# Decoder with two layers: the light and heavy attention heads computed in pairs, and the heavy heads placed between other stages

**Profiler page.** The page is one execution under the profiler, slowest core; times in us unless marked ns, Lnnn a source line. Parts: engine busy times, 40 slices in busy tenths (PEclk is TensorE's granted clock), DMA queues, the critical chain, the costliest instruction groups (busy, mean ns, idle before and its releaser), DMA issues. The chain is left out here.

```text
span 2292.6 us, 32928 instructions
## 1 busy us (share of the span) xinstructions
PE 2005.8 (87%) x12772; PEld 851.7 (37%) x12772; DVE 1317.0 (57%) x2673; ACT 884.2 (39%) x1492; POOL 831.1 (36%) x970
## 2 busy tenths in 40 slices
PE   7988777899998998979888887778999989989798
PEld 2223445444332333325523224454443323323255
DVE  5554685466666565634545446844666665656354
ACT  2554434243433443432125444332434334434321
POOL 3320321144345664660013202211443456646600
PEclk7799879899999999989958798798999999999899
DMA  3000000100001000000030000001000010000000
GB/s 110 1 1 1 1 1 1 44 1 1 1 1 56 1 1 1 1 1 1 9 113 1 1 1 1 1 1 44 1 1 1 1 56 1 1 1 1 1 1 10
DMA packets 24399, 27.02 MB, mean 12 GB/s; under 512 B 2885, under 2 KB 20398, under 8 KB 23726
## 3 DMA queue, kind: packets, MB, share of 16 engines
q1 hardware_dynamic: 24238, 24.83, 3.5%
HBM read 23.77 MB, written 1.05 MB: 11 GB/s over the span
## 5 line engine op out<-in xcount | busy, mean ns | idle before, releaser
L1874 DVE TENSOR_REDUCE peaks<-psum 128x2 f32<-128x1024 f32 (+3 forms) x320 | 308.3, 973 | 301.0 <-PE psum L1305 193.9
L1530 ACT ACTIVATE arena<-psum 128x1024 f32<-128x1024 f32 (+2 forms) x288 | 280.9, 975 | 290.9 <-PE psum L1335 290.8
L1354 PE MATMUL psum<-arena,v_arena 128*64 128x512 f32 (+4 forms) x1280 | 301.7, 558 | 0.4
L1886 DVE RECIPROCAL hx<-psum 128x512 f32<-128x512 f32 x64 | 214.9, 3358 | 114.6 <-PE psum L1368 114.6
L1330 PE MATMUL psum<-qk 64*128 64x512 f16 (+4 forms) x1920 | 236.4, 353 | 32.3 <-DVE qk L1864 10.4
L2202 POOL TENSOR_TENSOR arena<-arena 128x1024 f32<-128x1024 f32 x96 | 225.5, 2349 | 67.4 <-ACT arena L1530 63.4
L2211 POOL TENSOR_TENSOR o_arena<-o_arena,hx 128x512 f32<-128x512 f32 x64 | 81.2, 1268 | 435.1 <-DVE hx L1886 435.1
L1819 DVE TENSOR_REDUCE peaks<-psum 128x4 f32<-128x616 f32 (+2 forms) x160 | 150.3, 947 | 126.6 <-PE psum L983 65.0
L1305 PE MATMUL psum<-qk 64*128 64x512 f16 (+4 forms) x2304 | 213.3, 305 | 10.8 <-DVE qk L1864 7.9
L2166 POOL TENSOR_SCALAR arena<-arena,rden 128x128 f32<-128x128 f32 (+1 forms) x160 | 84.0, 526 | 308.1 <-DVE rden L1912 307.9
L2140 POOL TENSOR_TENSOR rstd<-ve,neg_half 128x4 f32<-128x4 f32 x40 | 40.6, 1016 | 349.5 <-DVE ve L1730 342.7
(11 more groups left out here) (301 smaller groups left out, 3443.3 us busy)
## 6 DMA issues: line engine op xcount, KB each, us to landing
w_b<-in_w_e SPq DMA_DIRECT2D x4, 1024.0 KB, 7.1
w_b<-in_w_qkv SPq DMA_DIRECT2D x2, 1536.0 KB, 9.1
w_a<-in_w_kv SPq DMA_DIRECT2D x2, 1024.0 KB, 6.0
x_t<-in_x_t SPq DMA_DIRECT2D x4, 256.0 KB, 3.1
x<-in_x SPq DMA_DIRECT2D x4, 256.0 KB
w_a<-in_w_kvl SPq DMA_DIRECT2D x2, 512.0 KB, 4.4
w_b<-in_w_o SPq DMA_DIRECT2D x2, 512.0 KB, 10.1
w_a<-in_w_ql SPq DMA_DIRECT2D x2, 512.0 KB, 3.8
```

The costliest lines, as they stand in the source:

```text
L1354: mm = pe.matmul(sums_bank[64 * h:64 * h + 64, q0:q1], v_wide[0:rows_, k, P * p + 64 * h:P * p + 64 * h + 64], dense[n % 2][0:rows_, h, at ...
L1530: act.activation(dense[n % 2][0:rows_, :, c0:c1], psum[0:rows_, at:at + 2, 0:c1 - c0], ACT.Exp).then_inc(duo_exp, 1)
L1874: ins = dve.tensor_reduce(dst, src, AXX, ALU.max, negate=True)
L1886: dve.reciprocal(share[n % 2], bk[:, :]).then_inc(misc.free, 1)
```

**Old kernel.**

| what | value |
|---|---|
| median of 3 runs | 2289.65 us (2285.61 to 2305.03) |
| profiled execution, own time | 2294.16 us |
| its span | 2292.6 us |
| PE, PE weight load | 2005.8 us (87%), 851.7 us (37%) |
| DVE, ACT, POOL | 1317.0 us (57%), 884.2 us (39%), 831.1 us (36%) |
| mean granted clock of PE | 0.919 of full speed |

**Reference program.**

```python
# light: 8 heads of 64, windows of 128 tokens
q, k, v = win(xn @ wq) * 64**-0.5, win(k), win(v)
light = softmax(q @ k.T) @ v
# routing: 50 steps of coordinate descent on two rows of scores per element
for _ in range(50):
    a = EPS * (logk - logsumexp((s + b) / EPS)); b = -relu(s + a)
sel = top_k(exp((s + a + b) / EPS), n)          # n = 128 queries, 256 keys
# heavy: 8 heads of 64, the 128 picked queries on the 256 picked keys
heavy = softmax(q_h @ k_h.T) @ v_h
y = layernorm(x + light @ wo_light + scatter(heavy @ wo_heavy))
# causal (next part): 16 heads of 64, 512 tokens, mask by frames of 32
```

**Patch.** The class of the one-by-one heads is gone. Light and heavy heads become duos of the kind that causal and latent heads have, without their split of queries and keys into two halves of 16 bits: their products stay in 32 bits. No POOL scaling, no transposes of probabilities and no copies of them are left; a light duo has one DVE maximum, one matmul of the peaks with an ACT copy, one exponential and one DVE reciprocal of 128x512. The order of the duos is new: heavy heads of element 0 lie between light duos of element 1, and those of element 1 between causal duos of element 0; the descents, picks, gathers and norms are placed anew, the border before the causal heads is gone, and the small results that had several PSUM banks (lanes `t_act`, `t_dve`, `g_dve`, `o_dve`) go through the single bank of `misc` or the ring of the duos. The picks' rows are copied to SBUF by ACT before DVE reads them.

```diff
-    yield Attention("light", H8, 2, range(H8), [P] * T, ...)
-    yield Attention("heavy", H8, 2, range(H8), [NKV], ...)
+    yield Wide("light", H8, T, False, [own], [[(0, 0, T, 0, P)]], [own])
+    yield Wide("heavy", H8, 1, False, [[(0, 0, 0, NKV)]], [[(0, 0, 1, 0, NKV)]], [[(0, 0, 0, NQ), (1, P, 0, NQ)]])
...
+        runs = [(light, 0, 0, 4), (light, 1, 0, 2), (heavy, 0, 0, 4), (light, 1, 2, 4), (causal, 0, 0, 2), (heavy, 1, 0, 4), (causal, 0, 2, 8),
+                (causal, 1, 0, 8), (latent, 0, 0, 8), (latent, 1, 0, 8)]
+        duos = [(st, j, p) for st, j, p0, p1 in runs for p in range(p0, p1)]
...
+            if st in (light, heavy):
+                across_put(w, 0.0, "duo score", st, n, 0)
+                across_put(w, 0.1, "duo peaks", st, n)
+                across_put(w + 1, -0.1, "duo crest", st, n)
+                across_put(w + 1, 6.0, "duo dots", st, n, 0)
+                across_put(w + 2, 1.0, "duo sum", st, n, 0)
+                across_put(w + 2, 1.1, "take duo", st, n)
+                across_put(w + 2, 3.5, "den", st, n)
+                across_put(w + 2, 3.6, "settle", st, n)
...
+        for k in range(CD_STEPS - 1):
+            across_put(0, 20.5 + 0.55 * k, "descend", light, 1)
...
+        for r in range(2):
+            for t in range(T):
+                across_put(0, 49.5 + 4 * r + t, "pick", light, 0, r, t)
+                across_put(11, 5.0 + 12 * r + 3 * t, "pick", light, 1, r, t)
...
-                    def border_across():
...
+                    def product(out_, h, st, n, kind, tile, other, start):
+                        own = slice(64 * h, 64 * h + 64)
+                        if not st.halves:
+                            q, keys = q_whole[own, n % 3, :], k_whole[own, n % 3, :]
+                            a, b = (q, keys) if kind == "score" else (keys, q)
+                            yield pe.matmul(out_, a[:, tile], b[:, other], start=start, stop=True, skip_group_check=True)
+                            return
...
                     def settle(st, n):
                         if n >= 2:
                             dve.wait_ge(duo_settled, n - 1)
                         bk = drain(misc, ("den", n))
-                        dve.reciprocal(share[n % 2], bk[:, :]).then_inc(misc.free, 1)
+                        w = st.nq * P
+                        dve.reciprocal(share(st, n)[:, 0:w], bk[:, 0:w]).then_inc(misc.free, 1)
...
-                    def normalise(st, u, t):
-                        ug = heads_before[st.name] + u
-                        pool.wait_ge(recip_ready.sem, units_before[st.name] + u * st.nq + t + 1)
-                        pr = probs_of(st, ug, st.tile(t))
-                        pool.tensor_scalar(pr, pr, rden[:, ug % 2, t:t + 1], 1.0, ALU.mult, ALU.mult).then_inc(probs_ready.sem, 1)
```

More of the change, by code:

```diff
@@ L59, in now, with __init__ @@
         return self.n.get(who, 0)
[L62 to L95, removed]
 class Wide:
-    def __init__(self, name, score_packs, peaks, dot_packs):
-        self.name, self.H, self.nq = name, H16, T
+    def __init__(self, name, heads, nq, halves, score_packs, peaks, dot_packs):
+        self.name, self.H, self.nq, self.halves = name, heads, nq, halves
         self.score_packs, self.peaks, self.dot_packs = score_packs, peaks, dot_packs
@@ L147, in decoder @@
         self_, cross = narrow_shapes()
-        light, heavy = shapes()
-        causal, latent = wide_shapes()
+        light, heavy, causal, latent = wide_shapes()
         psum = ctx.enter_context(nc.psum_tensor("psum", [P, 8, 512], F32))
@@ L227, in decoder @@
         k_duo = qk[:, 3 * S:6 * S + 3 * C].bitcast(F16).rearrange("p (n a s) -> p n a s", n=3, a=2)
-        dense = [part(arena, 6144 * n, [2, 3072]) for n in range(2)]
-        total = [part(arena, 12288 + 1024 * n, [2, S]) for n in range(2)]
+        q_whole, k_whole = part(qk, 0, [3, S]), part(qk, 3 * S, [3, S + C])
+        hot_q = [part(arena, 2048 * j, [T, NQ]) for j in range(J)]
+        hot_kv = [part(arena, 2048 * j + 512, [T, NKV]) for j in range(J)]
+        hot_qt = [arena[:, 2048 * j + 1536:2048 * j + 2048] for j in range(J)]
+        picked = [arena[:, 13312 + 512 * r:13824 + 512 * r] for r in range(2)]
+        low_out = arena[:, 12800:13312]
         w_self = part(w_a, 0, [4, D])
@@ L277, in col, with dense, total, share @@
             return cols[:, n:n + 1]
+        def dense(st, n):
+            return part(arena, 6144 * (n % 2), [2, 3072]) if st is latent else part(arena, 4096 + 2560 * (n % 2), [2, 1280])
+        def total(st, n):
+            return part(arena, (12288 if st is latent else 9216) + 1024 * (n % 2), [2, S])
+        def share(st, n):
+            return hx[n % 2][:, :] if st is latent else part(arena, 11264 + 512 * (n % 2), [S])
+        def crests_of(st, n):
+            v = ho[1][:, :, :].rearrange("p a s -> p (a s)") if st is latent else part(arena, 12288, [512])
+            return v.bitcast(BF16).rearrange("p (a s) -> p a s", a=2)[:, n % 2, :]
+        def out_t(st):
+            return low_out if st is heavy else out_t_full
+        def o_store(st, j, p):
+            return {"light": o_light[j], "heavy": ho[j]}.get(st.name, o_wide)[:, p, :]
         (BQ1, BK1, BQ2, BK2, GL, GH, G4, B4, GM, BM, GLAT, BLAT, BV1, BV2, BO4) = range(15)
@@ L331, in decoder @@
         use = {}
[L333 to L432, removed]
-        put(*divmod(half // 2, T), "descended", light, 0)
@@ L435, in decoder @@
-        put(*divmod(half // 2 + 2, T), "columns", light, 0)
-        a = (half // 2 + 3) // T
[L437 to L440, removed]
-            put(a + 2 + 2 * j, 1, "gather", heavy, j)
-            put(a + 2 + 2 * j, 3, "value", heavy, j)
-        for st in (light, heavy):
-            for p in range(st.units // 2):
-                put(base[st.name] + 2 * p - 2, 0, "project", st, p)
@@ L448, in decoder @@
         FEATURES_AT, LOGITS_AT, WEIGHTS_AT = 3, 4, 6
-        TURN_FROM = {"light": 1, "heavy": 1}
         quads = [(st, j, g) for st in (self_, cross) for j in range(J) for g in range(4)]
@@ L505, in decoder @@
         peaks_total, dots_total = ring_before.count("quad score"), ring_before.count("dots")
-        order += [("border", light), ("zero", light, 0), ("zero", light, 1)]
-        for g, t in sorted(key for key in between if key[0] < 0):
-            order += between[g, t]
-        def early(what, st, j):
-            return st is self_ or j < J - 1 or (st is cross and what in ("prep", "features"))
+        order += [("border", light)]
         def dots_done(n, k):
@@ L556, in decoder @@
-        duos = [(st, j, p) for st in (causal, latent) for j in range(J) for p in range(H16 // 2)]
-        first_duo = {(st.name, j): 8 * (J * (st is latent) + j) for st in (causal, latent) for j in range(J)}
+        runs = [(light, 0, 0, 4), (light, 1, 0, 2), (heavy, 0, 0, 4), (light, 1, 2, 4), (causal, 0, 0, 2), (heavy, 1, 0, 4), (causal, 0, 2, 8),
+                (causal, 1, 0, 8), (latent, 0, 0, 8), (latent, 1, 0, 8)]
+        duos = [(st, j, p) for st, j, p0, p1 in runs for p in range(p0, p1)]
@@ L558, in decoder @@
+        first_duo = {(st.name, j): n for n, (st, j, p) in enumerate(duos) if p == 0}
+        past_duos = {(st.name, j): n + 1 for n, (st, j, p) in enumerate(duos)}
         across = []
@@ L578, in decoder @@
             for k in range(packs):
-                across_put(n + 1, first + k * apart, "duo dots", st, n, k)
-                across_put(n + 1, first + k * apart + lag, "duo sum", st, n, k)
+                across_put(w + 1, first + k * apart, "duo dots", st, n, k)
+                across_put(w + 1, first + k * apart + lag, "duo sum", st, n, k)
             last = span + first + (packs - 1) * apart + lag
-            across_put(n, last + 0.4, "take duo", st, n)
-            late_den = span + (2.41 if duos[min(n + 1, len(duos) - 1)][0] is latent else 2.81) + span
+            across_put(w, last + 0.4, "take duo", st, n)
@@ L584, in decoder @@
+            late_den = 2 * span + (2.41 if duos[min(n + 1, len(duos) - 1)][0] is latent else 2.81)
             if n + 1 == len(duos):
                 late_den = last + 1.7
-            across_put(n, late_den, "den", st, n)
-            across_put(n, late_den + 0.01, "settle", st, n)
+            across_put(w, late_den, "den", st, n)
+            across_put(w, late_den + 0.01, "settle", st, n)
+        for at, *what in ((0.3, "untangle", cross, len(quads) - 1), (2.5, "turn out", cross, J - 1), (5.0, "end", cross, J - 1),
+                          (9.5, "end2", cross, J - 1), (12.2, "norm", light, J - 1), (12.3, "features", light, J - 1),
+                          (16.0, "norm2", light, J - 1), (17.0, "route", light, J - 1), (20.0, "descent", light, 0),
+                          (21.0, "normal", light, J - 1), (26.0, "duo value", light, J - 1, 0, 0), (32.0, "duo value", light, J - 1, 0, 1)):
+            across_put(0, at, *what)
@@ new lines, in decoder @@
+        for k in range(CD_STEPS - 1):
```

(125 more changed lines are left out.)

500 lines of the change are left out of this document (148 added, 352 removed).

**Predicted.** DVE was taken to bound the descent, each head's chain the heavy heads. Terms of 70, 15, 27, 36 and 10 us made 158 us against 185 and some 5, saving 64 us in two passes: 2226 us, range 2165 to 2282.

**Effect.** Slower: a run takes 2.2% more time than it did.

The changed kernel takes 2343.47 us (median of 4 runs, 2337.81 to 2356.53) against 2295.38 us before on the same chip: a ratio of 1.0221, 95% interval 1.0189 to 1.0252. It is about 50 us slower.

The account below looks back on a forecast made before the run.

Parts of the forecast that it names:

- the sum for the light duos: Light and heavy stage: four light duos at 4.8 us beside the descent, then 15 us and 27 us for the other four.
- the 70 us up to the end of the descent: First part of the stage, bound by DVE: four duos at 4.8 us, descent about 40 us, norms 10 us.
- the one with the picks: After the descent: the light duo that has the picks beside it, estimated at 15 us.
- three plain or picking light duos: After the descent: the three further light duos, estimated at 27 us together.
- the forecast gain of 32 us a pass: Light and heavy stage with causal opening: 158 us, against 185 us and some 5 us before; 64 us in all.
- The way to be slower: Light dens hold the shared PSUM bank for a 3.36 us reciprocal and stall heavy duos: 2315 us; slower by over 1%, 0.06.
- 16 boundaries: Boundaries and interleaved duos of a pass, heavy between causal, each losing 3 us on the shared bank in the slower case.
- the causal start: New chain into the first causal duo: 20 us more lost in the slower case.
- POOL's scaling: Heavy heads: 34.4 us of scaling, and its waits on the reciprocals, leave the chain that sets the pace.
- DVE's work: Light duos: not much taken away; reciprocal 3.36 us, maximum 973 ns, with small steps some 4.8 us a duo.
- The descent's end: Light and heavy stage, first pass: descent ends about 70 us after the stage begins at 233 us.

**Why the prediction was wrong.**

The forecast was 2226 us, 64 us faster; the kernel became about 50 us slower, ratio 1.0221 (1.0189 to 1.0252).

**The main cause.** Every light duo now ends in a DVE reciprocal of 128x512 that takes 3.36 us, on an engine that runs its list in order and is full or nearly so beside the descent and the picks, and it reads the one PSUM bank which the next crest (the matmul of the row maxima) and the next picks need. PE waited for it 31.0 us a pass. With a copy in place of the reciprocal of the light and heavy duos, and all else kept, the ratio fell from 1.0221 to 1.0035. The stretch from the last cross attention maxima to the first causal duo of element 1 fell from 367.9 to 346.3 us in the first pass and from 365.8 to 339.7 us in the second; before the change it was 340.1 and 341.8 us. With the reciprocals still computed, but the den (the row sums they divide by) first copied out of the bank by ACT, the stretch fell to 353.4 and 353.7 us: 26.6 of the 47.7 us that the copy gave back in two passes, 56%. By the timed ratios it is 43% (1.0141), with an interval too wide to tell it from 56%. So the hold on the bank is about half of it; the rest is, by difference, DVE's time.

**The step that failed** is the sum for the light duos. It put four of the eight inside the 70 us up to the end of the descent, and priced the other four after it at 42 us: 15 us for the one with the picks and 27 us for "three plain or picking light duos". It added up busy times and took the bank and DVE's queue as free. In the first pass of the kernel after, only two of the eight had their reciprocal when the descent ended at 308.1 us. The next four were done at 364.2 us, and the last two, with a norm and picks among them, took from the end of the last heavy reciprocal of element 0 at 385.9 us to 427.1 us: about 97 us for six duos where the sum had 42 us for four. The four heavy duos between them took 21.8 us, 5.4 us each where the sum had 4.5 us. The copy in place of the reciprocal takes the 97 us to about 82 us only. So the reciprocal explains why the kernel became slower than before, but not why the forecast gain of 32 us a pass is missing: even with the copy the kernel is level with the one before. Beside the descent PE was busy 18.19 us in 49.8 us, where before it was 32.26 us in 46.5 us, and this work came later; why is argued below and was not tested alone.

**The way to be slower was named, but placed elsewhere.** The prediction gave a slower kernel a chance of 0.06, by stalls of 3 us at the single bank in each of 16 boundaries and heavy duos between causal ones. The bank was right, the place was not: of the 31.0 us of waits at most 2.4 us lie behind 427 us, where the heavy duos alternate with causal ones; the rest is with the light duos, their picks and the first heavy ones. Its sum is also off: 16 losses of 3 us are 96 us in two passes, which against the 64 us of gain gives 2322 us before anything is lost at the causal start, not 2315 us.

**POOL's scaling, wrong in worth.** Taking POOL's scaling out of the chain was to win in the heavy heads. POOL's work did go (97.13 to 69.78 us in the stretch), but before the change PE waited for POOL only 9.7 us a pass. POOL's own idle time at the reciprocal, 119.2 us, had been read as if the chain cost PE as much. PE was busy 278.83 of 340.1 us in the stretch, much of it presumably with other heads while POOL waited.

**DVE's work.** That the change wouldn't take much DVE work away was right, but it added 17.3 us a pass where the sum had some 5 us. A light maximum took 1224 ns (priced at 973 ns), and the heavy duos' reciprocal of 958 ns wasn't priced by itself. The reciprocal is dear per column: 3356 ns for 512 columns and 958 ns for 128 is 6.2 ns for each added column, where in the kernel before a copy from PSUM took 692 and 291 ns, 1.0 ns a column. The Trainium skill, in VectorE: DVE Perf Modes, under "First, the fixed hardware budget", says that the reciprocal is an iterative divide on the vector pipe with a repeat count of 8. The 6.2 ns against 1.0 ns fit that.

**Nearly right: the descent's end.** It was put about 70 us after the stage begins at 233 us, and came at 308.1 us, 75 us. But that it ends about as early as before (311.4 us) says nothing on what PE has done by then. PE's granted clock was 0.70 there and 0.79 in the next 110 us, a mix of its levels of 1.2 and 2.4 GHz. With the den copied out of the bank by ACT the whole stretch of the first pass ran at 0.90 where it was 0.87, and PE's instructions, the same in number, took 267.5 us where they took 278.1 us. The Trainium skill, in TensorE: Matmul & The Clock Gate, Part 1, says that a PE which idles falls to the lower level and that activity releases it. The trace agrees in so far as the clock rose when PE's waits on the reciprocal went. So part of the gain seems to have come from the clock; how much wasn't separated.

**What was blamed and isn't the cause.** The longest wait of the trace, 26.1 us before the routing scores are turned into columns, gave nothing when the columns were moved behind other PE work (ratio 1.0228). The new order gave no gain in time either when it was undone, with all light duos first, then all heavy ones, then the causal ones (1.0220).

**Open.** With the copy, 8 us remain by the timed ratio; by the trace it is 6.2 us more than before in one pass and 2.2 us less in the other, which is within the noise of this measure. What stays open is the missing gain. DVE had 9.0 us less work in the stretch than before the change and POOL 27.1 us less, and yet nothing was won, so the new order or its chains cost what that should have given. That PE has too little laid beside the descent is an argument; spreading the descent's instructions over 3.6 duos in place of 2.3, together with the plain order of heads, didn't bring it back, and it wasn't tried alone.

**What to carry to other kernels.**

Moving the division from one reciprocal a row to one an output element takes it off the probabilities, but makes one long instruction out of short ones; count what it holds while it runs and while it stands in its engine's queue, and copy the operand out of a shared PSUM bank first. Where an in-order engine is full, ask how much work the others have in hand beside it, not when it ends. The longest wait in a list is no cause until an edit that removes it moves the time: here one wait of 26 us was worth nothing, and 31 us a pass of waits of at most 8.8 us were worth 12 to 14.5 us.

**What was not expected of the hardware.**

The narrow stage ahead of the change, whose code isn't touched, ended between 215.6 and 231.8 us in the profiled runs of the eight kernels (before, after and six experiments). The granted clock goes with it: 0.87 over the stage in the shortest (the stagger undone), 0.79 in the longest (the columns moved). In the longest, the clock was 0.52 from 120 to 160 us with PE busy 39.54 of 40 us, where in the kernel after it was 0.90 with 36.11 us. So a PE that is busy nearly all the time was seen at the lower level for tens of microseconds, in one execution and not in another. A difference of one span alone can't show an effect below 1% here. The distance between two points of the work did better: it came out at 353.4 us in both kernels in which ACT copies the den out of the bank, which is luck to the tenth, since their second passes gave 353.7 and 352.5 us and the two passes of the kernel with the copy differ by 6.6 us.
